# Blank rows of the expert lists written at the boundary, and 14 unread products on TensorE there

**Profiler page.** The page is one execution under the profiler, slowest core; times in us unless marked ns, Lnnn a source line. Parts: engine busy times, 40 slices in busy tenths (PEclk is TensorE's granted clock), DMA queues, the critical chain, the costliest instruction groups (busy, mean ns, idle before and its releaser), DMA issues.

```text
span 2171.9 us, 57052 instructions
## 1 busy us (share of the span) xinstructions
PE 1788.2 (82%) x21704; PEld 1276.9 (59%) x21704; DVE 1480.0 (68%) x2927; ACT 1201.8 (55%) x2609; POOL 1014.0 (47%) x962
## 2 busy tenths in 40 slices
PE   2679997979797979797979797979797875799990
PEld 1346565656565656465656465656464643799990
DVE  1568785858585858585858585858585644677772
ACT  0257665656565657575757565757575753355550
POOL 1454453535353536363636363636363422455554
PEclk6899998989898989898989898989898977899995
DMA  6432223232223232222222222232322020343227
GB/s 229 116 76 58 65 63 93 66 92 67 90 68 90 68 90 68 90 68 90 68 89 69 89 69 88 69 89 66 92 65 70 11 93 15 101 105 82 72 62 237
DMA packets 132353, 181.76 MB, mean 84 GB/s; under 512 B 44504, under 2 KB 101464, under 8 KB 131160
## 3 DMA queue, kind: packets, MB, share of 16 engines
q1 hardware_dynamic: 110480, 115.35, 21.3%
q10 hardware_dynamic: 13160, 45.32, 5.7%
q0 software_dynamic: 8448, 17.45, 2.5%
HBM read 81.97 MB, written 60.96 MB: 66 GB/s over the span
## 4 chain that ended last, share of the span: by engine, by line
PE 48%; DVE 18%; DMA 12%; POOL 8%; issue 7%; ACT 5%; SPq 2%; POOLq 0%; ACTq 0%; DVEq 0%
DMA part_m<-part_s 10%; PE banks L1289 6%; PE turn L1154 5%; PE turn L1126 4%; PE banks L1111 4%; DVE rowmax L837 4%; POOL k L543 4%; DVE prob L842 4%; PE banks L1060 3%; PE banks L1276 3%; PE banks L1233 3%; PE work L1276 3%; PE work L1164 3%; PE banks L1069 3%; PE banks L1093 2%
## 5 line engine op out<-in xcount | busy, mean ns | idle before, releaser
L837 DVE TENSOR_REDUCE rowmax<-banks 128x16 f32<-128x1024 f32 x192 | 233.3, 1215 | 294.1 <-PE banks L1104 243.8
L625 ACT ACTIVATE prob<-prob 128x1024 f32<-128x1024 f32 x192 | 203.1, 1058 | 159.2 <-DVE prob L842 159.1
L637 ACT COPY probT<-turn 128x512 f32<-128x512 f32 x384 | 206.4, 590 | 61.9 <-PE turn L1126 61.2
L842 DVE TENSOR_TENSOR prob<-banks,rowmax 128x1024 f32<-128x1024 f32 x192 | 235.0, 1224 | 6.6
L1093 PE MATMUL banks<-bias,ident_b 64*64 64x512 bf16 x768 | 84.8, 429 | 177.2 <-POOL wide L512 67.6
L512 POOL TENSOR_TENSOR qk<-qk,part_m 128x512 f32<-128x512 f32 x128 | 161.3, 1276 | 145.9 <-DMA part_m<-part_s 145.6
L1126 PEld LDWEIGHTS turn<-ident_s,prob 128*128 128x128 f32 x1536 | 176.8, 145 | 73.1 <-ACT prob L625 39.4
L518 POOL TENSOR_TENSOR prob<-prob,rowinv 128x1024 f32<-128x1024 f32 x64 | 121.7, 1901 | 206.2 <-DVE rowinv L858 206.2
L618 ACT COPY v<-banks 64x512 f32<-64x512 f32 (+1 forms) x320 | 152.2, 495 | 118.7 <-PE banks L1069 115.5
L1126 PE MATMUL turn<-ident_s,prob 128*128 128x128 f32 x1536 | 209.3, 281 | 7.1 <-POOL prob L518 6.2
L555 POOL DMA_INDIRECT queue<-packed,slot x128 | 128.5, 1004 | 184.2 <-DVE slot L941 152.9
(11 more groups left out here) (146 smaller groups left out, 3896.9 us busy)
## 6 DMA issues: line engine op xcount, KB each, us to landing
part_m<-part_s SPq DMA_DIRECT2D x512, 128.0 KB, 2.4
queue<-in_pads ACTq DMA_DIRECT2D x16, 2080.0 KB
prob<-queue SPq DMA_DIRECT2D x136, 65.0 KB, 1.9
k<-parts SPq DMA_DIRECT2D x32, 256.0 KB, 4.2
x_s<-in_x SPq DMA_DIRECT2D x16, 256.0 KB, 10.9
c_s<-in_ctx SPq DMA_DIRECT2D x16, 256.0 KB, 11.1
residual<-in_x SPq DMA_DIRECT2D x16, 256.0 KB, 2.8
m_s<-in_m SPq DMA_DIRECT2D x32, 128.0 KB, 3.0
```

The lines of the kernel that those rows point to most:

```text
L625: done(nc.scalar.activation(pr, pr, ACT.Exp, scale=float((D1 if a else D0) ** -0.5)), stream("act_exp", a))
L637: done(nc.scalar.copy(probT[:, 4 * half:4 * half + 4], turn[:, half, :]), stream("act_pt", a))
L837: link(nc.vector.tensor_reduce(rowmax[:], sc, AX.X, ALU.max), "A" if a else "Z")
L842: done(nc.vector.tensor_tensor(pr, sc, rowmax[:].unsqueeze(2).to_broadcast([P, H, S]), ALU.subtract), stream("dve_sub", a))
```

**Old kernel.**

| what | before |
|---|---|
| time, median of 3 runs | 2175.87 us |
| the profiled execution: its time, its span | 2174.1 us, 2171.9 us |
| busy: PE, DVE, ACT, POOL | 1788.2, 1480.0, 1201.8, 1014.0 us |
| DMA in the span | 181.76 MB, HBM read 81.97 MB, written 60.96 MB |
| mean granted clock of TensorE, of full | 0.899 |
| chain that ended last, share of part_m<-part_s | 10% |
| blank rows, queue<-in_pads | 16 issues of 2080.0 KB |
| partner moves, issue to landing, min/median/max | 2.3/2.4/23.6 us |
| one iteration, from one blank-row issue to the next (326.26 to 435.47) | 109.21 us |

**Reference program.**

```python
def moe_ffn(x, gate_w, exp_w1, exp_w2, sh_w1, sh_w2):     # 8 experts, 2 of them for each token
    xf = x.reshape(-1, d)
    sh = silu(einsum('nd,hd->nh', xf, sh_w1))
    sh = einsum('nh,dh->nd', sh, sh_w2)
    logits = einsum('nd,ed->ne', xf, gate_w)
    topk_vals, topk_idx = top_k(logits, 2)
    topk_gates = softmax(topk_vals, axis=-1)
    gates = zeros((n, 8)).at[arange(n)[:, None], topk_idx].set(topk_gates)
    h = silu(einsum('nd,ehd->neh', xf, exp_w1))
    eo = einsum('neh,edh->ned', h, exp_w2)
    sel = einsum('ned,ne->nd', eo, gates)
    return (sh + sel).reshape(b, s, d)
```

**Patch.**

- `lay` and its 13 calls in the loop and 3 at the start go, and with them the copy to the tails of the lists. The spare tiles behind the lists are still filled at the start.
- GpSimd no longer waits for blank rows ahead of a scatter.
- Once the lists' ends are known, VectorE writes them out as integers (`ends_i`), and SyncE, at the boundary, loads each into a register and writes 128 blank rows (65 KB) from that end on, eight transfers in all. They and the spare tiles must have landed before the first tile is fetched.
- `s_table` counts to 2 now: the ends, then the tables.
- TensorE, through with the last group, repeats one product (128x128 weights, 512 columns, fp32) 14 times into a bank that nobody reads, and waits for the tables after that.

```diff
-    laid = queue[0:E * CAP].rearrange("(e r) f -> e r f", e=E)
...
+            sp.wait_ge(s_table, 1)
+            for e in range(E):
+                end = sp.value_load(ends_i[0:1, e:e + 1], min_val=0, max_val=E * CAP - P)
+                sp.dma_start(queue[bass.ds(end, P)], pads[e]).then_inc(s_blank, 16)
+            sp.wait_ge(s_spare, 16)
+            sp.wait_ge(s_blank, 16 * E)
             sp.wait_ge(s_queue, 16 * 2 * TILES * groups)
-            sp.wait_ge(s_table, 1)
+            sp.wait_ge(s_table, 2)
...
                         if t == 0:
                             after(pool, "dve_slot", ib, 0)
-                            pool.wait_ge(s_pads[ib % 4], 16 * (ib // 4 + 1))
-                            if is_zero(ib):
-                                pool.wait_ge(s_tail, 32)
...
-            def lay(g):
-
-                act.dma_start(laid[:, g * G:(g + 1) * G], pads[0:E]).then_inc(s_pads[g % 4], 16)
...
                     elif kind == "ST":
-                        if ib + 3 < groups:
-                            lay(ib + 3)
...
-            for g in range(3):
-                lay(g)
-            act.dma_start(laid[:, tokens:], pads[0:E, 0:P]).then_inc(s_tail, 16)
-            act.dma_start(queue[E * CAP:], pads[E:].rearrange("e r f -> (e r) f")).then_inc(s_tail, 16)
+            act.dma_start(queue[E * CAP:], pads[E:].rearrange("e r f -> (e r) f")).then_inc(s_spare, 16)
...
+            nc.vector.tensor_copy(ends_i[:], fill[:]).then_inc(s_table, 1)
             made(nc.vector.tensor_tensor(used[:], fill[:], r_first, ALU.subtract))
...
-            dve.wait_ge(s_table, 1)
+            dve.wait_ge(s_table, 2)
...
+            def keep_busy(count):
+
+                for _ in range(count):
+                    nc.tensor.matmul(banks[:, 4], ident_s[:], hn3T[:], start=True, stop=True)
...
-            pe.wait_ge(s_table, 1)
+            keep_busy(14)
+            pe.wait_ge(s_table, 2)
```

More of the change, by code:

```diff
@@ L254, in build @@
         tile_id, tile_exp = sb("tile_id", [P, tiles], I32), sb("tile_exp", [P, tiles], I32)
-        dst = sb("dst", [P, 4], I32)
+        dst, ends_i = sb("dst", [P, 4], I32), sb("ends_i", [P, E], I32)
         XR = 12
@@ L311, in build @@
         s_queue = sem("queued")
-        s_pads, s_tail = [sem(f"pads_laid{r}") for r in range(4)], sem("last_pads_laid")
+        s_spare, s_blank = sem("spare_tiles_laid"), sem("lists_filled_up")
         s_exp = sem("load_experts")
@@ L1309, in blank_tiles @@
 def blank_tiles(tokens):
[L1311 to L1314, removed]
+    rows = np.zeros((2 * E, P, P + 2), np.float32)
+    rows[:, :, P + 1] = 2 * tokens + np.arange(2 * E * P).reshape(2 * E, P)
+    return rows
 def layout(inputs):
```

**Effect.** New time over old: 0.9217, so faster.

The kernel after took 2003.68 us (median of 4 runs, 2003.1 to 2007.91) against 2176.03 us before: ratio 0.9217, 95% interval 0.9199 to 0.9235. It is 172 us faster. The prediction was 1950 us with a range of 1905 to 1995 us, so the direction held, and the gain was forecast about a third too large (225 us for 172 us).

The account below looks back on a forecast made before the run. It took the first part to be bound by partner moves waiting behind blank-row copies, with every engine standing still. Terms 163 + 20 + 40 + 2 = 225 us off 2175.9 gave 1951 us, predicted as 1950, range 1905 to 1995 us.

Parts of the forecast that it names:

- The main cause: First part of the kernel: 2,080 KB blank-row copies delay the partner moves queued behind them, stalling all engines; 163 us in the loop.
- The rival: Pipeline groups: stalls come from the group's own input loads, so nothing is won there; 2185 us, with slower given 0.01.
- 12.5 us per copy in the loop: Loop: of 14.5 us of GpSimd's waits per copy, 12.5 us come back for each of 13 copies, 163 us.
- The 20 us for the clock: Loop: TensorE restarts at the full clock once the copies go, 1.5 us more per copy, 20 us.
- The 40 us at the start: First 110 us: three copies and two small ones go, weight loads remain; 40 of 59.1 us of GpSimd's waits come back.
- The boundary: Hand-over to the experts: 14 unread products keep TensorE's clock up for the first expert tiles, worth 2 us at most.
- The eight issues of blank rows: Boundary: eight 65 KB transfers behind register loads take 7.5 us from about 1842 and end before the last scatter lands, off the path.

**Why the direction was right and the gain too large.**

**The main cause, as forecast.** The copies of blank rows held up the partner moves, and behind them all engines came to a stop (in the iteration looked at none was busy from 447.3 to 450.3 us). With the 13 copies of the loop put back alone, unread and waited for by nobody, the kernel took 2147.8 us, 144.1 us more than the kernel after; with the three at the start put back alone it took 2031.8 us, 28.1 us more. Together that is 172.2 us, the whole of the 172 us that were won, to within the few us to which such differences hold. The rival, that the stalls belonged to the group's own loads of inputs, is out: those loads are all still there.

**What the forecast had not said: it is the place, not the bytes alone.** With the same 13 copies issued 11.4 us later in the iteration the kernel took 2004.4 us, as fast as without any. At the old place they ran beside the last four partner moves of a group, which were used 10.3 us later (15.63 us from issue to use before, 5.36 us after), and behind those moves the first scores of the next group, and with them every engine, wait. Behind the later issue the DMA engines of the kernel after have nothing to move for 6 us and then little, and the unchanged time shows that the moves which do run there have slack.

**The step that failed: 12.5 us per copy in the loop.** The forecast divided all of GpSimd's waits for moves outside the first 110 us by the 13 copies, 14.5 us each, and left 2 us of that standing. The path got 9.0 us per copy: from the issue of the moves to the first scores the kernel before takes 18.2 us and the kernel after 9.2 us (means of the 13 iterations), 117 us in all where this term promised 163 us. There are two reasons. First, part of the waits was never the copy's: outside the first 110 us GpSimd waits 184.0 us for moves before the change and 52.2 us after it, and these 4.0 us per copy, nearly all at other moves of the iteration, are there with the copy or without. Only the one long wait behind the copy, 10.5 us before and 0.4 us after, was to be had. Second, about 1 us of that was not on the path either, since TensorE has work of its own left when the moves are in. It was not so that every engine stood through the whole stretch: TensorE was busy for 2.57 and ScalarE for 3.27 of the 6 us from 442 us on. Reading one iteration's waits one by one, and not the total, would have shown the first. (The total itself was read a little high: the 59.1 us that were taken off it for the first 110 us are those of one group of additions, and another group has 5.1 us more there.)

**The 20 us for the clock: about as much came.** 1.5 us per copy were forecast because TensorE would no longer restart at half clock behind the stall. Before the change the scores started at a granted clock of 0.50 of full, and their 64 products took 1.95 us; after it they start at 1.00 and take 1.10 us. From there on TensorE spends 4.7 us of an iteration at half clock before and 0.3 us after, and its busy time in a full iteration fell from 94.2 to 92.0 us. The loop and the iteration behind it got 137.6 us shorter and the wait accounts for 117 us, so 21 us lie behind the start of the scores. No run changed the clock and nothing else, so that all 21 us are the clock's is not shown. With copies of half the size put back, iterations with the same wait took 102.5 or 105.6 us; in the two compared, 1.5 us of it came where TensorE ran for 6 us at half clock in place of 3. What did not go is the first fall of the clock, in the hand-over itself (0.66 and 0.77 in the 12 us from the base store on): the products of the values (3.75 us before, 3.74 us after) run at half clock in both kernels. The Trainium skill, "TensorE: Matmul & The Clock Gate", section "What's actually happening", puts it as a default state that is throttled and that activity releases. The trace agrees: the clock fell to 0.50 while TensorE stood from 444.6 to 453.5 us, and was back at 1.00 once it had worked again for 4 us.

**The 40 us at the start: 28 us came.** GpSimd's waits for moves in the first 110 us went from 64.2 us to 39.9 us, and its first wait from 37.3 us to 17.5 us, and the first base store came 27.9 us earlier. What is left of it is the way to the first rows and the moves behind the weights and inputs, which the forecast had named and priced too low; that they are what fills the 17.5 us is read from the trace (the DMA engines are 0.91 busy from 10 to 20 us) and was not tried.

**The boundary: 2 us forecast, 0 measured.** The eight issues of blank rows were to take 7.5 us and stay off the path. They took SyncE 9.87 us, 1.23 us each with their register load, the last goes out at 1687.33 us and lands at 1689.75 us, and the chain of waits runs through them: the first fetch goes out 0.67 us later than before. The products make that good: the first down product comes 1.0 us earlier than before, and without the products 1.2 us later than with them. From the last base store to the end both kernels take the same, 330.67 and 330.69 us, and without the products the kernel took 2005.0 us against 2003.7 us, which is no difference that the runs can show.

**The sum.** 163 + 20 + 40 + 2 = 225 us were forecast. In the two traces the terms are 117 + 21 + 28 + 0, 166 us (172 us between the medians): 46 of the 59 us that are missing are those of the wait in the loop, 12 those of the start.

**What to carry to other kernels.**

A large transfer that nobody waits for can still be the dearest thing in a loop, if it runs beside a small transfer that everybody waits for. Before removing it, look where in the iteration the small transfers are on the chain of waits, and try to issue it elsewhere: here an issue 11 us later made the loop's copies free. And when a wait is priced by its total, subtract what the same wait costs in places where the suspect isn't present, and what other work would fill it.

**What the runs showed of the hardware.**

The copy and the moves sit in different queues, ScalarE's and SyncE's, and yet a copy of 2,080 KB delayed the moves by 10.3 us and one of 1,040 KB by 5.8 us. The Trainium skill, "DMA: Bandwidth & Descriptors", section "Queues, rings and completion order", says that each DMA engine takes its queues in turn, a packet at a time, so separate queues share the same engines; the delay across queues agrees with that. That it grows with the copy's size is the runs' own finding.

The traces' records of single DMA packets show how coarse these turns are. In the kernel before the copy issued at 435.47 us ran as 40 packets of 53,248 bytes, eight of them at a time, 2.0 to 3.3 us each, from 437.0 to 449.2 us, while no packet of SyncE's queue was over 4,096 bytes. The half-size copy issued at 402.97 us ran as 32 packets of 33,280 bytes, eight at a time, 1.2 to 2.1 us each, from 404.6 to 411.4 us. So the copy ran for 12.2 us at the full size and for 6.8 us at half, close to what it added to the moves' way (10.3 and 5.8 us). That a small packet stands behind one of these large ones at each turn would explain it; it is an inference from the sizes and times, and no run changed the size of the packets alone.

TensorE's clock fell while the unread products were already running. In the kernel after TensorE had stood for 2.2 us, began the products at 1676.62 us at the full clock, and ran them at 0.50 from 1678 us to some time after 1681 us; only then did the clock stay up, across the later pause of 2 us too. Windows of 1 us (length; us busy and, in brackets, instructions of TensorE, its weight loads, VectorE, ScalarE and GpSimd; granted clock; busy share of the DMA engines; GB/s):

```profile
1677.00:1678.00 1.00, 1.00 (x4) 0.39 (x3) 0.96 (x2) 0.00 (x0) 0.70 (x1) 1.00 0.28 84
1678.00:1679.00 1.00, 1.00 (x3) 0.48 (x2) 0.90 (x4) 0.00 (x0) 0.96 (x1) 0.50 0.20 67
...
1681.00:1682.00 1.00, 1.00 (x3) 0.38 (x2) 0.96 (x2) 0.00 (x0) 0.92 (x1) 0.80 0.22 71
1682.00:1683.00 1.00, 1.00 (x3) 0.40 (x3) 0.97 (x2) 0.00 (x0) 0.69 (x2) 1.00 0.64 133
```

The products took 13.95 us in all, where 14 of them at the spacing of the later ones (0.86 us each, two instructions) would take 12.0 us.
